# A column difference added to the image filter's update by an accumulating transfer, and new instruction orders

## What was changed

In the 30 units of the text stage VectorE no longer adds the column half of the divergence (`fb`) to the row half (`fa`). The column difference is formed with its sign turned; VectorE forms `4 o - fa` in the buffer, and GpSimd's queue then issues a transfer from SBUF to SBUF that adds `fb` to it (512 KB). The tanh waits for the transfer. `fb` has two buffers in turn (the second one in `x`, free until the fusion). The 10 units of the fusion keep VectorE's addition, as a subtraction. The order of the pieces in nearly all step functions of TensorE, ScalarE and VectorE is new.

```diff
+def sums_of(j):
+    return 16 * (round_of(j) + 1)
...
+        fb_own, fb_text = f3[:, 1], x[:].rearrange("p a t n -> p (a t n)")[:, 0:RPP * IMG].rearrange("p (r c) -> p r c", r=RPP)
+        fb_of = lambda j: fb_text if j < TEXT_ITERS and j % 2 == 0 else fb_own
...
+            def add_columns(it):
+                pool.wait_ge(s["div_c"], it + 1)
+                pool.wait_ge(s["dve_div"], it + 1)
+                pool.dma_start(u_ring[ring_of(it)][:, 0:RPP, 0:IMG], fb_of(it), accum_op=ALU.add).then_inc(added[ring_of(it)], 16)
...
             def block_step(k, it):      # GpSimd
                 scale_attn(k)
                 carry_bias(k)
+                add_columns(it)
                 scale_ffn(k)
+                add_columns(it + 1)
...
             def block_step(a, f, it):   # TensorE
...
                 values(a)
-                turn_ffn(f)
                 hold_clock(a)
                 hold_clock(a)
+                turn_ffn(f)
...
             def filter_out(it):         # ScalarE
-                act.wait_ge(s["dve_div"], it + 1)
+                if it < TEXT_ITERS:
+                    act.wait_ge(added[ring_of(it)], sums_of(it))
+                else:
+                    act.wait_ge(s["dve_div"], it + 1)
...
             def divergence_columns(it): # VectorE
-                tt(fb, p0[:, :, 1:], p0[:, :, 0:IMG], ALU.subtract).then_inc(s["div_c"], 1)
+                tt(fb_of(it), p0[:, :, 0:IMG], p0[:, :, 1:], ALU.subtract).then_inc(s["div_c"], 1)
...
             def divergence_both(it):    # VectorE
-                tt(fa, fa, fb, ALU.add).then_inc(s["div_rc"], 1)
+                tt(fa, fa, fb_own, ALU.subtract).then_inc(s["div_rc"], 1)
...
             def divergence_out(it):     # VectorE
-                dve.wait_ge(s["div_rc"], it + 1)
+                if it < TEXT_ITERS:
+                    dve.wait_ge(s["div_r"], it + 1)
+                else:
+                    dve.wait_ge(s["div_rc"], it + 1 - TEXT_ITERS)
...
             def block_step(a, f, it):   # VectorE
                 columns_apart(it)
-                rows_apart(it)
                 columns_weighed(it)
+                advance_columns(it)
                 moments_attn(f)
                 head_max(a, 0)
                 shift_attn(f)
-                advance_columns(it)
+                rows_apart(it)
+                head_max(a, 1)
                 rows_weighed(it)
                 advance_rows(it)
                 flux_rows(it)
                 flux_cols(it)
-                head_max(a, 1)
+                columns_apart(it + 1)
                 divergence_columns(it)
                 divergence_rows(it)
-                divergence_both(it)
+                columns_weighed(it + 1)
                 divergence_out(it)
-                columns_apart(it + 1)
                 head_max(a, 2)
                 head_max(a, 3)
-                columns_weighed(it + 1)
                 rows_apart(it + 1)
...
                 reciprocals(a, 1)
-                divergence_both(it + 1)
-                normalise(a, 0)
-                normalise(a, 1)
                 divergence_out(it + 1)
                 if f < BLOCKS - PAIRS:
                     shift_ffn(f)
+                normalise(a, 0)
                 if f >= BLOCKS - PAIRS:
                     norm_ffn_last(f)
+                normalise(a, 1)
```

More of the change, by code:

```diff
@@ L274, in build @@
         l_img = [sem(f"l_img{p}") for p in range(PAIRS)]
+        added = [sem(f"added{r}") for r in range(RING)]
         halo_u = [sem(f"halo_u{r}") for r in range(RING)]
@@ L563, in fuse_end @@
                 scale_y(n)
+            add_columns(0)
             for k in range(1, LAST):
@@ L785, in seam_step @@
                 ff2(f, range(2, 6))
+                ff2(f, range(6, 7))
                 turn_probs(a, 2, 1)
-                ff2(f, range(6, 7))
+                ff2(f, range(7, 8))
+                turn_attn(a + 1)
                 turn_rden(a, 0)
-                turn_x(0)
                 attend(a, 2)
                 turn_probs(a, 3, 0)
+                keys(a + 1, 1)
+                turn_probs(a, 3, 1)
+                keys(a + 1, 0)
+                attend(a, 3)
+                turn_rden(a, 1)
+                queries(a + 1)
+            def seam_step(a, f, it):
+                carry_attn(f)
+                hold_clock(a)
+                project_out(f)
+                scores(a, 0)
+                values(a)
+                turn_ffn(f)
+                hold_clock(a)
+                turn_probs(a, 0, 0)
+                ff1(f, 0)
+                ff1(f, 1)
+                ff1(f, 2)
+                turn_probs(a, 0, 1)
+                scores(a, 1)
+                fuse_start()
+                attend(a, 0)
+                turn_probs(a, 1, 0)
+                ff1(f, 3)
+                carry_ffn(f)
+                turn_probs(a, 1, 1)
+                ff2(f, range(0, 1))
+                ff2(f, range(1, 2))
+                ff2(f, range(2, 6))
+                attend(a, 1)
+                turn_probs(a, 2, 0)
+                ff2(f, range(6, 7))
+                turn_probs(a, 2, 1)
+                turn_x(0)
+                turn_rden(a, 0)
+                attend(a, 2)
+                turn_probs(a, 3, 0)
+                fuse_keys(0)
+                turn_probs(a, 3, 1)
                 ff2(f, range(7, 8))
-                turn_probs(a, 3, 1)
-                fuse_keys(0)
                 attend(a, 3)
@@ L814, in first_step @@
                 turn_probs(0, 1, 1)
+                attend(0, 1)
                 turn_probs(0, 2, 0)
-                attend(0, 1)
                 turn_probs(0, 2, 1)
+                turn_rden(0, 0)
                 turn_attn(1)
-                turn_rden(0, 0)
+                attend(0, 2)
                 turn_probs(0, 3, 0)
-                attend(0, 2)
                 keys(1, 1)
@@ L967, in fuse_first @@
                 ff1(LAST, 1)
+                tile_attend(0, 0, 1)
                 tile_turn(0, 1, 0)
-                tile_attend(0, 0, 1)
                 ff1(LAST, 2)
-                tile_turn(0, 1, 1)
                 tile_scores(0, 2)
[L973 to L976, removed]
                 carry_ffn(LAST)
                 ff2(LAST, range(0, 1))
+                tile_turn(0, 1, 1)
                 ff2(LAST, range(1, 2))
+                tile_attend(0, 1, 0)
+                tile_attend(0, 1, 1)
+                tile_turn(0, 2, 0)
+                ff1(LAST, 3)
+                tile_turn(0, 2, 1)
                 ff2(LAST, range(2, 3))
                 tile_attend(0, 2, 0)
-                tile_turn(0, 2, 1)
+                tile_attend(0, 2, 1)
                 ff2(LAST, range(3, 4))
-                tile_attend(0, 2, 1)
                 ff2(LAST, range(4, 6))
@@ L1018, in fuse_step @@
                 tile_scores(n, 2)
+                ff_in(n - 1, 7)
                 tile_attend(n, 1, 1)
@@ L1028, in fuse_step @@
                 turn_o(n)
+                ff_out(n - 1, 2, range(0, 1))
                 fuse_out(n, 2)
@@ L1045, in fuse_late @@
                 ff_in(n - 1, 2)
+                ff_in(n - 1, 3)
                 tile_turn(n, 0, 0)
-                ff_in(n - 1, 3)
                 ff_out(n - 1, 0, range(0, 1))
+                tile_scores(n, 1)
                 ff_in(n - 1, 4)
-                tile_scores(n, 1)
+                tile_turn(n, 0, 1)
                 tile_attend(n, 0, 0)
-                tile_turn(n, 0, 1)
+                ff_out(n - 1, 0, range(1, 2))
                 ff_in(n - 1, 5)
+                tile_turn(n, 1, 0)
                 ff_in(n - 1, 6)
+                ff_in(n - 1, 7)
                 tile_attend(n, 0, 1)
-                ff_out(n - 1, 0, range(1, 2))
-                tile_turn(n, 1, 0)
                 tile_scores(n, 2)
-                ff_in(n - 1, 7)
                 tile_attend(n, 1, 0)
@@ L1075, in fuse_late @@
                 fuse_out(n, 1)
+                turn_x(n + 1)
                 fuse_out(n, 2)
                 fuse_out(n, 0)
-                turn_x(n + 1)
+                ff_out(n - 1, 2, range(1, 2))
+                fuse_keys(n + 1)
                 ff_out(n - 1, 2, range(2, 4))
-                fuse_keys(n + 1)
                 fuse_queries(n + 1)
@@ L1088, in fuse_end @@
                 ff_in(n - 1, 1)
+                tile_turn(n, 0, 0)
                 ff_in(n - 1, 2)
-                tile_turn(n, 0, 0)
                 ff_in(n - 1, 3)
-                tile_scores(n, 1)
                 tile_attend(n, 0, 0)
                 ff_in(n - 1, 4)
+                tile_scores(n, 1)
                 tile_turn(n, 0, 1)
+                ff_in(n - 1, 5)
                 ff_out(n - 1, 0, range(0, 1))
-                ff_in(n - 1, 5)
+                ff_in(n - 1, 6)
                 tile_turn(n, 1, 0)
+                tile_attend(n, 0, 1)
                 tile_scores(n, 2)
-                tile_attend(n, 0, 1)
                 tile_turn(n, 1, 1)
-                ff_in(n - 1, 6)
                 ff_in(n - 1, 7)
```

(196 more changed lines are left out.)

171 lines of the change are left out of this document (44 added, 127 removed).

## The computation

```python
# image filter: 8 images of 256 x 256, 10 iterations
u = sigmoid(o / 0.5)
for _ in range(10):
    u_nabla = conv(u, nabla_w)                       # row and column differences
    q = max(q - 0.5 * (u_nabla[:, 0] * vf1 + u_nabla[:, 1] * vf0), 0)
    Tq = conv(stack([vf1 * q, vf0 * q]), div_w)      # row part + column part
    u = sigmoid((o - Tq) / 0.5)
u1 = (o - Tq) / 0.5
# text: 8 x 128 tokens, 4 transformer layers, width 256, 16 heads, hidden width 1024
# fusion: h = concat([u1, text]); h += window attention(layernorm(h)); h += spiking ffn(layernorm(h))
```

## Where the time went without the edit

| | |
|---|---|
| time, median of 3 runs | 978.92 us (978.58 to 980.41) |
| the profiled execution's own time | 977.23 us |
| its span | 975.1 us |
| granted TensorE clock, mean | 0.984 |

### Profiler output for the unedited kernel

One profiled execution on the slowest core, in us unless ns is written; L12 is line 12 of the kernel. 1 busy time (PEld: TensorE's weight loads), 2 busy tenths in 40 slices (PEclk: granted clock), 3 DMA queues, 4 the chain that ended last, 5 costly groups with the idle time before them and its releaser, 6 DMA issues.

```text
span 975.1 us, 18722 instructions
## 1 busy us (share of the span) xinstructions
PE 896.1 (92%) x6860; PEld 686.3 (70%) x6860; DVE 829.2 (85%) x1160; ACT 702.5 (72%) x2252; POOL 129.7 (13%) x151
## 2 busy tenths in 40 slices
PE   6699999999999999999998999989989898999997
PEld 5477777777777777777776776757666666767675
DVE  2799999999999999999999977989999998243442
ACT  2787787787787787787787686585857586776742
POOL 4211111111111111201101201101010000000000
PEclk8799999999999999999999999999999999999999
DMA  5402210301011200011200200000101011000000
GB/s 152 163 18 76 66 44 17 115 11 55 12 44 33 98 12 23 12 46 31 97 20 9 71 17 28 12 23 12 39 12 43 10 41 41 16 28 1 17 1 33
DMA packets 24923, 38.98 MB, mean 40 GB/s; under 512 B 4000, under 2 KB 20608, under 8 KB 23552
## 3 DMA queue, kind: packets, MB, share of 16 engines
q1 hardware_dynamic: 24448, 36.74, 11.7%
q0 software_dynamic: 384, 1.05, 0.5%
HBM read 22.21 MB, written 5.24 MB: 28 GB/s over the span
## 4 chain that ended last, share of the span: by engine, by line
PE 54%; DVE 24%; ACT 13%; issue 7%; DMA 1%; POOL 0%; another core or an unknown queue 0%; DVEq 0%; POOLq 0%; SPq 0%; ACTq 0%
PE ps_t L713 12%; PE ps_t L936 6%; ACT prob L1182 5%; PE ps_t L659 5%; PE ps_m L947 4%; PE ps_y L702 3%; DVE neg_max L1892 3%; PE ps_s L918 2%; PE ps_t L947 2%; PE ps_s L598 2%; DVE f L1832 2%; PE ps_s L671 2%; DVE p L1868 2%; PE ps_s L649 2%; PE ps_s L893 2%
## 5 line engine op out<-in xcount | busy, mean ns | idle before, releaser
L1182 ACT ACTIVATE prob<-ps_s,neg_max 128x128 f32<-128x128 f32 x512 | 182.9, 411 | 17.5 <-DVE neg_max L1892 17.5
L1182 ACT ACTIVATION_READ_ACCUMULATOR prob<-ps_s,neg_max 128x1 f32 x512 | 128.6, 251 | 0.0
L713 PE MATMUL ps_t<-w,hidT 128*128 128x256 f32 x512 | 120.3, 382 | 0.0
L1190 ACT ACTIVATE probT<-ps_t 128x512 f32<-128x512 f32 x128 | 79.9, 624 | 41.5 <-PE ps_t L659 40.5
L713 PEld LDWEIGHTS ps_t<-w,hidT 128*128 128x128 f32 x512 | 93.3, 190 | 13.4 <-issue 2.8
L936 PE MATMUL ps_t<-km,w_fc 128*128 128x384 f32 x256 | 91.2, 500 | 2.4 <-ACT km L1402 2.3
L659 PE MATMUL ps_t<-ident,prob 128*128 128x128 f32 x512 | 82.9, 286 | 7.6 <-ACT prob L1182 6.1
L1892 DVE TENSOR_REDUCE neg_max<-ps_s 128x8 f32<-128x1024 f32 x64 | 76.2, 1211 | 6.3 <-PE ps_s L649 6.3
L659 PEld LDWEIGHTS ps_t<-ident,prob 128*128 128x128 f32 x512 | 58.0, 143 | 32.8 <-issue 19.1
L936 PEld LDWEIGHTS ps_t<-km,w_fc 128*128 128x128 f32 x256 | 47.5, 195 | 31.3 <-ACT km L1402 3.6
L702 PE MATMUL ps_t<-hT_f,w 128*128 128x256 f32 x256 | 63.7, 392 | 3.8 <-ACT hT_f L1194 3.8
(11 more groups left out here) (205 smaller groups left out, 2025.6 us busy)
## 6 DMA issues: line engine op xcount, KB each, us to landing
w<-in_w SPq DMA_DIRECT2D x8, 1024.0 KB, 6.9
p<-p SPq DMA_DIRECT2D x80, 63.0 KB
w_attn<-in_w_attn SPq DMA_DIRECT2D x4, 768.0 KB, 5.2
out<-w SPq DMA_DIRECT2D x7, 384.0 KB, 3.4
u_own<-u_own SPq DMA_DIRECT2D x40, 63.0 KB
o_all<-in_o SPq DMA_DIRECT2D x4, 512.0 KB, 4.9
filtered<-f_out SPq DMA_DIRECT2D x4, 512.0 KB, 2.6
x<-filtered SPq DMA_DIRECT2D x8, 256.0 KB, 2.9
```

The source lines that it names most:

```text
L713: last = mm(ps_t[:, 0, D * t:D * t + D], hidT[:, m, P * t:P * t + P], w2[:, m], start=False, stop=(m == MC - 1), skip_group_check=True)
L1182: last = A(prob[:, n % 2, hh], ps_s[n % 2][:, hh], ACT.Exp, scale=-1.0, bias=neg_max[:, n % 2, hh:hh + 1], accum_out=den)
L1190: A(probT[:, 4 * half:4 * half + 4].rearrange("p h k -> p (h k)"), ps_t[:, 1], ACT.Copy).then_inc(s["act_pT"], 1)
```

## Timing with the edit

New time over old: 0.9847, so faster.

| | before | after |
|---|---|---|
| time, median | 978.90 us (978.58 to 980.41) | 964.50 us (962.22 to 966.46) |
| ratio, with its 95% interval | | 0.9847 (0.9834 to 0.9861) |
| the profiled execution's own time | 977.23 us | 966.46 us |
| its span | 975.1 us | 964.7 us |
| one block step, shift to shift | 35.91 us | 34.66 us |

A forecast was written before the change was run, and what follows sets the result against it. VectorE was taken to bound the text stage, with TensorE the next limit once 2.45 us a step left VectorE. A gain of 1.0 us a step, 14 us in all, gave 965 us, within 951 to 983.

The forecast's parts named there:

- VectorE sets the pace, and 2.45 us of it go: Text stage: VectorE, busy 98.81 of 100 us, sets the pace; two additions of 1.225 us leave each 35.9 us step.
- Only about 1.0 us of a step comes back: Text stage block steps: of at most 1.9 us that can go, 1.0 us a step was counted as gained.
- the sum of 14 us: Text stage: total gain forecast, from 1.0 us in each of 14 block steps.
- TensorE ... becomes the next limit: Block step: TensorE, keeping all its work, limits next, so at most 1.9 us of 35.9 us can go.
- The floor of 34.0 us: Block step: TensorE's busy share of the 35.9 us step, taken as the least a step can take.
- TensorE's 1.1 us wait for the normalised rows would not vanish: Block step: TensorE's 1.1 us wait for ScalarE's rows hangs on VectorE's moments and stays, despite two filler groups ahead.
- The transfer nearly fits: Second tanh of a step: some 5.5 us free for the transfer, against 4.9 us for a plain 512 KB load.
- the free room: From VectorE's last filter operation to the normalisation, 5.8 us; less 1.1 tanh, plus 0.8 products: some 5.5 us for the transfer.
- The way to slower, ScalarE blocked by the transfer: Text stage: a 9 us transfer blocks ScalarE 3.5 us a step; 14 steps lose 1.5 each, about 1000 us; slower 0.19.
- New orders of the fusion stage count as nothing: Fusion stage: it keeps its work, and its new orders were counted as no change in time.

## Afterwards

### Why the prediction was right, and where it missed

The main cause is VectorE's relief. VectorE was busy 98.8 of 100 us in the text stage and had two additions of 1.225 us in each block step; without them a regular step is 34.66 us long and not 35.91, and twelve steps in a row took 416.7 us and not 430.3. These 13.6 us are nearly all of the 14.4 us measured. Two runs carry it. With the new orders kept and the addition back on VectorE, the step was 35.93 us and VectorE again 98.96% busy. With the transfer and the old orders of the block steps, the kernel took 1067.9 us. So the relief is the gain, and the orders are what lets it through: they brought nothing by themselves. Of the orders only the place of one tanh was tested alone; whether the other moves are needed stays open.

- **VectorE sets the pace, and 2.45 us of it go.** Right. The additions were 1.225 us each and VectorE's busy time fell by 33.2 us over the kernel.
- **Only about 1.0 us of a step comes back.** Right in kind, a little small: 1.25 us in most regular steps, 1.13 on average over twelve. That the sum of 14 us came out so closely is in part luck: the twelve regular steps gained 13.6 us, and the last ones of the text stage, counted at 1.0 us each, gained nothing.
- **"TensorE ... becomes the next limit."** This step failed. At 34.66 us the step was still set by way of VectorE's queue: 33.1 us busy (95.56% of 34.66), two waits that it did not have before, 0.68 us for GpSimd's root ahead of the shift and 0.42 us for ScalarE's reciprocals ahead of a product, and some 0.4 us of short gaps. The chain of a step stays on TensorE for 24 us, goes by these reciprocals into VectorE's queue, where three column operations stand ahead of the shift that the normalisation needs, and by ScalarE's normalisation back to TensorE. With the next column difference moved in front of the two waits, all of VectorE's work kept, the waits were gone and the step was 34.17 us. That is TensorE's side, as the run with one more VectorE operation left out came to the same 34.17 us and VectorE then waited for TensorE. The floor of 34.0 us that was worked out from TensorE's busy share was near, in part by luck: TensorE was busy for 33.4 us of these 34.17 (97.87%), and 0.66 us of the rest is a wait for ScalarE's exponentials.
- **TensorE's 1.1 us wait for the normalised rows would not vanish.** Wrong: it fell from 12.1 to 2.7 us in 11 steps. The fillers now stand ahead of it, and there are no more of them than there were. Another wait came instead, 8.2 us in 11 steps for ScalarE's exponentials, which was not foreseen.
- **The transfer nearly fits.** It fits. Most transfers took 5.5 us from the start of the issue to the landing, just what was thought free, and the slowest 6.7. But the free room was mis-sized: from the end of VectorE's last filter operation (327.14) to the end of the shift that the normalisation needs (335.10) are 8.0 us, above all because VectorE's two new waits, 1.1 us, lie in between. Less 1.1 us of tanh that leaves 6.9 us. A usual transfer with 0.55 us of waiting for GpSimd needs 6.0 of them, and ScalarE then still waited for the shift; the slowest one needed 7.2, and the normalisation came 0.25 us late. With the transfer taken out altogether the step was 34.63 us, 0.03 us shorter.
- **The way to slower, ScalarE blocked by the transfer.** It was real, but sits at the other tanh. The sum looked only at the second tanh of a step. With nothing but the first tanh put back to its old place, the kernel took 1100.7 us: ScalarE stood still for 8.3 us, TensorE and VectorE behind it, and the step was 44.35 us; the last 1.8 of the 9.7 us lost in a step are, by an estimate, TensorE's work at the lower clock behind its own 7.9 us of standing still. In the change this tanh stands behind four more groups of exponentials, where the transfer (issued at 314.39 us, landed 5.5 us later) is done: the tanh starts at 321.04 us, and no wait for it shows.
- **New orders of the fusion stage count as nothing.** Right: 345.0 us against 344.9 us between the same two operations.

### What to carry to other kernels

When an operation goes from a full engine to a transfer, the saving and the latency are two accounts: the saving is capped by the next engine and by the waits in the full engine's own queue, and the latency costs nothing only if every consumer's place in its in-order queue is behind the landing. Move each consumer first and ask of each one what stands between; here one tanh in its old place cost 136 us, over nine times what the whole change brings. And an engine at 95% busy can still hold the step: add the short waits in its queue to its busy time before naming another engine, and follow the chain of one step, for the limit can be a loop through several engines.

### What the runs showed of the hardware

GpSimd's small operations depend on what VectorE runs beside them. The bias product (128 x 512) took 1.83 us before, beside a column difference, and 1.04 us after, beside a maximum out of PSUM:

```profile
L518 POOL TENSOR_TENSOR hT_r<-hT_f,cols 128x512 f32<-128x512 f32 x12 | 22.0, 1833 | 149.3 <-DVE u_own L1887 50.0 <-DVE u_third L1887 49.7 <-DVE qz L1887 49.6
L507 POOL TENSOR_TENSOR var_eps<-mv,eps_c 128x2 f32<-128x2 f32 x11 | 11.9, 1083 | 130.4 <-DVE mv L1908 130.4
...
L499 POOL TENSOR_TENSOR var_eps_a<-mv_a,eps_c 128x2 f32<-128x2 f32 x11 | 2.1, 194 | 64.7 <-DVE mv_a L1908 64.7
```

```profile
L531 POOL TENSOR_TENSOR hT_r<-hT_f,cols 128x512 f32<-128x512 f32 x12 | 12.5, 1040 | 159.1 <-DVE qz L1913 53.3 <-DVE u_third L1913 52.9 <-DVE u_own L1913 52.9
```

These are the groups of GpSimd by line, 100 to 500 us, of the kernel before and of the kernel after. The same 128 x 2 addition takes 0.194 us beside a maximum and 1.083 us beside a filter operation of VectorE. One of the two roots of a step takes 1.71 us after, beside VectorE's filter update, and the other 0.72 us beside a maximum; the long one is what VectorE then waits 0.68 us for: an engine can delay itself through GpSimd. For the contention the Trainium skill has a rule in "SBUF — State Buffer", section "Who interferes with whom": a VectorE instruction with two SBUF inputs contends with a GpSimd instruction that reads SBUF. The traces agree. No run here took the contention away by itself.

An accumulating transfer of 512 KB inside SBUF took 5.5 us in the median from the start of its issue to the landing, 1.32 us of issue included, the same for all six pairs of buffers, and at most 6.7 us. The Trainium skill's fit in "DMA: Bandwidth & Descriptors", section "Anatomy of one DMA — SWDGE (gpsimd) path", 2.0 us plus bytes over 436 GB/s, would be an estimate of 3.2 us; the measurement decides.

VectorE's own operations were not slowed by such transfers: a row difference that started at 315.42 us, inside the transfer from 314.39 to 319.9, took 1.21 us, and the mean of this operation is 1.22 us before and after, 100 to 500 us, though 12 of the 23 now run beside a transfer. TensorE's clock fell while it stood still: in the run with the tanh put back it ended its work at 337.4 us and stood still until 345.33; up to 348.9 it then worked without a pause. The granted clock was 1.00 from 338 to 342 us (2.4 GHz), 0.50 from 342.2 to 348.9 (1.2 GHz), and 1.00 on average from 349.1 to 386; over the kernel it was 0.937 against 0.980.
